# First graph step fed from the normalised x, and a reordered start, in a gated graph network on 8 cores

### What is the reference?

```python
h = jnp.maximum(_layernorm(x, axis=-1), 0.0)
x = x + _L0_gnn_ref(h, adj, weight, w_ih, w_hh, b_ih, b_hh)

def _L0_gnn_ref(x, adj, weight, w_ih, w_hh, b_ih, b_hh):
    A = (adj != 0).astype(x.dtype)
    h = x
    for i in range(3):
        m = jnp.einsum('bnd,de->bne', h, weight[i])
        aggr = jnp.einsum('bst,bsd->btd', A, m)
        h = _gru_cell(aggr, h, w_ih, w_hh, b_ih, b_hh)
    return h
```

### What was edited?

For the first step of every set the nodes of the product with A are taken straight from the normalised x: ScalarE applies the relu to it and writes the high half (`take_first_nodes_high`), and for sets 0, 2 and 3 writes the relu in f32 as well, from which GpSimd subtracts the high half (`first_nodes_low`); for set 1 VectorE makes the low half (`second_nodes_low`). The turning of the halves and their copies out of PSUM are gone from these steps. The high half of the first state is written by ScalarE from PSUM in one more activation (`take_first_high`) and no longer by VectorE.

In the start, the pack of gate weights comes in two transfers: `w_hh` and the biases, and behind set 1 of x the weights of the folds. The folds of steps 0 and 1 come after the turning of set 0, into banks A and F, the five matmuls of `stay_awake` go, and the fold of step 2 moves from the end of the first step into the step of set 1 that is the fourth in `ORDER`, into bank D. Set 1's first step has a list of its own, `step_of_second`. On VectorE the statistics of set 1 come before the folded weights, and its aggregation behind the adjacency of set 0.

```diff
--- before.py
+++ after.py
@@ -33,7 +33,8 @@
 
 GRU, ROWS, COLS, PROJ = (stage * SETS for stage in range(4))
 
-GRU_PACK = dict(gnn_weight_T=STEPS * P, wih_T=3 * P, whh_T=3 * P, b_ih=3, b_hh=3)
+GRU_PACK = dict(whh_T=3 * P, b_ih=3, b_hh=3, gnn_weight_T=STEPS * P, wih_T=3 * P)
+STATE_COLS = 3 * P + 6
 PACK = dict(L1_Wa=P + 2, L2_Wa=P + 2, L1_W_T=P, L2_W_T=P, Wqkv_T=3 * P, bqk=2, Wo_T=P, Wff1_T=DFF,
             bff1=DFF // P, Wff2_T=DFF, ln1_g=1, ln1_b=1, bv=1)
 ROW_PACK = dict.fromkeys(("bo_row", "ln1_g_row", "ln1_b_row", "b2_row", "ln2_g_row", "ln2_b_row"), P)
@@ -173,15 +174,19 @@
     sem = mk.sem
     gru_pack = mk.sb("gru_pack", [P, sum(GRU_PACK.values())])
     gp = unpack(gru_pack[:], GRU_PACK)
+    folds_in = sem("folds_in")
     gru_in, pack_in, rows_in = sem("gru_in"), sem("pack_in"), sem("rows_in")
     ident_ready, marks_ready, select_ready = sem("ident_ready"), sem("marks_ready"), sem("select_ready")
     own_row, early_sigmoid = mk.sb("own_row", [P, BLOCKS_OF_PAIR]), mk.sb("early_sigmoid", [P, G])
     fold_mm, high, gates_ready, scores_mm, scores_ready, rest_ready = (
         sem(n) for n in ("fold_mm", "high", "gates_ready", "scores_mm", "scores_ready", "rest_ready"))
-    fold_b = (banks["A"], banks["B"], banks["B"])
+    fold_b = (banks["A"], banks["F"], banks["D"])
 
     def load_gates(sp):
-        sp.dma_start(gru_pack[:], io["gru_pack"]).then_inc(gru_in, 16)
+        sp.dma_start(gru_pack[:, 0:STATE_COLS], io["gru_pack"][:, 0:STATE_COLS]).then_inc(gru_in, 16)
+
+    def load_folds(sp):
+        sp.dma_start(gru_pack[:, STATE_COLS:], io["gru_pack"][:, STATE_COLS:]).then_inc(folds_in, 16)
 
     def load_rest(sp):
         sp.dma_start(w["pack"][:], io["pack"]).then_inc(pack_in, 16)
@@ -232,7 +237,7 @@
             nc.tensor.matmul(bank[:], w["identb"][:], w["identb"][:].unsqueeze(1).broadcast_to([P, G, P]), start=True, stop=True)
 
     def fold_gates(pe, steps):
-        pe.wait_ge(gru_in, 16)
+        pe.wait_ge(folds_in, 16)
         for l in steps:
             nc.tensor.matmul(fold_b[l][:, 0:3 * P], gp["gnn_weight_T"][:, l * P:(l + 1) * P], gp["wih_T"],
                              start=True, stop=True).then_inc(fold_mm, 1)
...
@@ -297,7 +302,7 @@
 
 
 
-def gated_graph(nc, mk, io, w, x_sb, adj, norm, wt, banks):
+def gated_graph(nc, mk, io, w, x_sb, adj, norm, wt, first_nodes, banks):
 
 
 
...
@@ -324,6 +331,17 @@
     def number(t, k, s):
         return (t * STEPS + k) * STREAMS + s
 
+    def first_b(m):
+        return hn_b[1] if m == 1 else r_b[m % 2]
+
+    def halved_by_pool(m):
+
+        return (0, 2, 3).index(m) + 1
+
+    def turned_before(t, k, s):
+
+        return (t * (STEPS - 1) + k - 1) * STREAMS + s
+
     def following(t, k, s):
         c = number(t, k, s) + 1
         return ORDER[c] if c < len(ORDER) else None
@@ -345,6 +363,7 @@
         nodes_in(0)
         wt.load_gates(sp)
         nodes_in(1)
+        wt.load_folds(sp)
         edges_in(0)
         edges_in(1)
         wt.load_rest(sp)
@@ -358,7 +377,7 @@
 
             if m >= STREAMS:
                 pe.wait_ge(r_ready, last_step(m - STREAMS))
-            turn_z(nc, pe, norm, w, GRU + m, r_b[m % 2])
+            turn_z(nc, pe, norm, w, GRU + m, first_b(m))
 
         def stay_awake(m, times):
             pe.wait_ge(r_ready, last_step(m))
@@ -388,18 +407,26 @@
             c = number(t, k, s)
             if (t, k, s) == (0, 0, 0):
                 pe.wait_ge(wt.gates_ready, 1)
-            folding = (t, k, s) == (0, 1, 0)
-            for part, ready in ((0, hi_ready), (1, lo_ready)):
-                pe.wait_ge(ready, c + 1)
-                for g in range(G):
-                    inst = nc.tensor.transpose(turn_b[s][part][:, graph(g)], split[s][:, part, graph(g)], w["ident16"][:])
-                inst.then_inc(nodes_mm, 1)
+            folding = (t, k) == (0, 1)
+            for part in range(2):
+                if k > 0:
+                    pe.wait_ge((hi_ready, lo_ready)[part], (turned_before(t, k, s) if part == 0 else c) + 1)
+                    for g in range(G):
+                        inst = nc.tensor.transpose(turn_b[s][part][:, graph(g)], split[s][:, part, graph(g)],
+                                                   w["ident16"][:])
+                    inst.then_inc(nodes_mm, 1)
+                elif part == 0:
+                    pe.wait_ge(first_ready, t * STREAMS + s + 1)
+                else:
+                    pe.wait_ge(lo_ready, c + 1)
                 if part == 0 and not folding:
                     product(r_b[s], w["whh"], 0, split[s], ALL[:2], start=True)
             if k == STEPS - 1 and s == 1:
                 to_features((t + 1) * STREAMS)
-            if folding:
+            if folding and s == 0:
                 wt.fold_scores(pe, r_b[s])
+            elif folding:
+                wt.fold_gates(pe, range(2, STEPS))
             else:
                 product(r_b[s], w["whh"], 0, split[s], ALL[2:])
             if c > 0:
@@ -408,9 +435,12 @@
                 pe.wait_ge(A_ready, t * STREAMS + s + 1)
                 after(pe, x_ready, (t - 1) * STREAMS + s + 1)
             if (t, k) == (0, 0):
-                pe.wait_ge(wt.gates_ready, (2, STEPS + 1)[s])
+                pe.wait_ge(wt.gates_ready, 2)
             for part in range(2):
-                pe.wait_ge(nodes_ready, 2 * c + part + 1)
+                if k > 0:
+                    pe.wait_ge(nodes_ready, 2 * turned_before(t, k, s) + part + 1)
+                else:
+                    pe.wait_ge((first_nodes_hi, first_nodes_lo)[part], t * STREAMS + s + 1)
                 for g in range(G):
                     inst = nc.tensor.matmul(agg_b[s][:, graph(g)], nodes[s][:, part, graph(g)],
                                             graphs_of(A, t * STREAMS + s)[:, g],
@@ -419,9 +449,9 @@
             product(z_b[s], w["whh"], 1, split[s], ALL, start=True)
             product(hn_b[s], w["whh"], 2, split[s], ALL, start=True, stop=True)
             if folding:
-                pe.wait_ge(wt.scores_ready, 1)
+                pe.wait_ge((wt.scores_ready, wt.gates_ready)[s], (1, STEPS + 1)[s])
                 product(r_b[s], w["whh"], 0, split[s], ALL, start=True)
-            if (k, s) == (0, 0):
+            if (k, s) == (0, 0) and t > 0:
                 to_features(t * STREAMS + 1)
             pe.wait_ge(agg_hi_ready, c + 1)
             product(r_b[s], w["Wc"][:, k], 0, agg[s], ALL[:2])
@@ -429,19 +459,45 @@
             pe.wait_ge(agg_lo_ready, c + 1)
             product(r_b[s], w["Wc"][:, k], 0, agg[s], ALL[2:], stop=True).then_inc(r_mm, 1)
             product(z_b[s], w["Wc"][:, k], 1, agg[s], ALL[2:], stop=True).then_inc(z_mm, 1)
-            if (t, k, s) == (0, 0, 0):
-                pe.wait_ge(wt.gates_ready, 3)
-                wt.fold_gates(pe, range(2, STEPS))
+
+        def step_of_second():
+
+            pe.wait_ge(A_ready, 2)
+            for part in range(2):
+                pe.wait_ge((first_nodes_hi, first_nodes_lo)[part], 2)
+                for g in range(G):
+                    inst = nc.tensor.matmul(agg_b[1][:, graph(g)], nodes[1][:, part, graph(g)], graphs_of(A, 1)[:, g],
+                                            start=part == 0 and g == 0, stop=part == 1 and g == G - 1)
+            inst.then_inc(agg_mm, 1)
+            pe.wait_ge(first_hi_ready, 2)
+            product(r_b[1], w["whh"], 0, split[1], ALL[:2], start=True)
+            candidate(0)
+            pe.wait_ge(wt.gates_ready, 3)
+            product(z_b[1], w["whh"], 1, split[1], ALL[:2], start=True)
+            pe.wait_ge(first_ready, 2)
+            product(hn_b[1], w["whh"], 2, split[1], ALL[:2], start=True)
+            pe.wait_ge(lo_ready, 2)
+            product(r_b[1], w["whh"], 0, split[1], ALL[2:])
+            product(z_b[1], w["whh"], 1, split[1], ALL[2:])
+            product(hn_b[1], w["whh"], 2, split[1], ALL[2:], stop=True)
+            pe.wait_ge(agg_hi_ready, 2)
+            product(r_b[1], w["Wc"][:, 0], 0, agg[1], ALL[:2])
+            product(z_b[1], w["Wc"][:, 0], 1, agg[1], ALL[:2])
+            pe.wait_ge(agg_lo_ready, 2)
+            product(r_b[1], w["Wc"][:, 0], 0, agg[1], ALL[2:], stop=True).then_inc(r_mm, 1)
+            product(z_b[1], w["Wc"][:, 0], 1, agg[1], ALL[2:], stop=True).then_inc(z_mm, 1)
 
         def run():
             wt.wake(pe)
             pe.wait_ge(wt.ident_ready, 8)
-            wt.fold_gates(pe, range(0, 1))
-            wt.stay_awake(r_b[0], 5)
             to_features(0)
-            wt.fold_gates(pe, range(1, 2))
+            wt.fold_gates(pe, range(0, 2))
+            step(0, 0, 0)
+            to_features(1)
+            step_of_second()
             for t, k, s in ORDER:
-                step(t, k, s)
+                if (t, k) != (0, 0):
+                    step(t, k, s)
                 if k == 0 and s == 0 and t > 0:
                     to_nodes(t * STREAMS - 1)
                 if k == STEPS - 1 and s == 1:
@@ -454,40 +510,69 @@
         return parts
 
```

(88 more changed lines are left out.)

### What did one profiled run look like?

How to read it: one execution, slowest core, us unless ns; L and a number is a source line. 1 busy time by engine, 2 the same in 40 slices (tenths; PEclk the granted TensorE clock), 3 DMA queues, 4 the chain that set the end, 5 groups by cost and what they waited for, 6 DMA issues and landing times.

```text
span 232.0 us, 5912 instructions; the slowest of 8 cores (229.7 to 232.0 us)
## 1 busy us (share of the span) xinstructions
PE 207.5 (89%) x2304; PEld 133.0 (57%) x2304; DVE 186.8 (81%) x564; ACT 145.2 (63%) x312; POOL 69.5 (30%) x69
## 2 busy tenths in 40 slices
PE   7989999999999887779899999978989999999960
PEld 3444544565444455558785666645656766876760
DVE  3699999898889697688888997866766689778883
ACT  4146566666666565888978767487645466556650
POOL 4012232322275742111123210099800120130262
PEclk9999999999999999999999999999999999999996
DMA  5980000000000000000000032120000000000112
GB/s 135 296 263 24 0 0 0 3 1 0 3 0 1 0 3 0 0 0 3 3 0 3 1 93 70 48 71 3 3 6 3 3 4 3 0 1 3 45 58 77
DMA packets 4251, 7.13 MB, mean 31 GB/s; under 512 B 640, under 2 KB 2432, under 8 KB 4096
## 3 DMA queue, kind: packets, MB, share of 16 engines
q1 hardware_dynamic: 4224, 6.76, 10.1%
HBM read 4.14 MB, written 1.05 MB: 22 GB/s over the span
## 4 chain that ended last, share of the span: by engine, by line
PE 54%; DVE 25%; ACT 7%; issue 6%; DMA 3%; POOL 3%; DVEq 1%; SPq 0%; POOLq 0%
PE bankG L1548 3%; PE bankF L1311 3%; DMA wt_gru_pack<-in_gru_pack 3%; DVE norm_stats L121 2%; DVE norm_z L156 2%; PE bankH L1548 2%; DVE gru_state L581 2%; DVE gru_kept L575 2%; PE bankH L1322 2%; PE bankD L376 2%; PE bankA L1196 2%; DVE h L156 2%; DVE gru_split L508 2%; PE bankE L376 2%; PE bankA L376 1%
## 5 line engine op out<-in xcount | busy, mean ns | idle before, releaser
L145 POOL TENSOR_TENSOR norm_rstd<-norm_vareps,minus_half 128x4 f32<-128x4 f32 x16 | 16.4, 1023 | 52.8 <-DVE norm_vareps L131 52.8
L598 POOL TENSOR_TENSOR gru_zh<-gru_z,gru_state 128x512 f32<-128x512 f32 x8 | 10.2, 1270 | 24.7 <-ACT gru_z L481 24.7
L156 DVE TENSOR_SCALAR norm_z<-x_sb,norm_mv,norm_rstd 128x128 f32<-128x128 f32 x48 | 15.0, 374 | 0.5 <-POOL norm_rstd L145 0.5
L121 DVE BATCH_NORM_STATS2 norm_stats<-x_sb 128x6 f32<-128x128 f32 x64 | 13.9, 279 | 1.6 <-DMA x_sb<-in_x 1.4
L145 POOL TENSOR_TENSOR ffn_norm_rstd<-ffn_norm_vareps,minus_half 128x4 f32<-128x4 f32 x4 | 4.1, 1024 | 30.0 <-DVE ffn_norm_vareps L131 30.0
L1468 POOL TENSOR_TENSOR ffn_rstd<-ffn_vareps,minus_half 128x4 f32<-128x4 f32 (+1 forms) x5 | 4.9, 980 | 19.1 <-DVE ffn_vareps L1673 19.0
L1548 PE MATMUL bankG<-pack,ffn_hidden 128*128 128x128 f32 x80 | 10.0, 280 | 0.5 <-ACT ffn_hidden L1581 0.5
L478 ACT ACTIVATE gru_r<-bankD,b_rz 128x512 f32<-128x512 f32 x6 | 4.1, 687 | 9.9 <-PE bankD L376 9.9
L1548 PEld LDWEIGHTS bankG<-pack,ffn_hidden 128*128 128x128 f32 x80 | 9.6, 191 | 1.2 <-DVE ffn_y L1653 0.9
L598 POOL TENSOR_TENSOR gru_zh<-gru_z,gru_first 128x512 f32<-128x512 f32 x4 | 5.1, 1266 | 17.2 <-ACT gru_z L481 17.2
L1311 PE MATMUL bankF<-attn_probs,v 128*17 128x128 f32 x256 | 10.1, 276 | 0.0
(11 more groups left out here) (387 smaller groups left out, 773.1 us busy)
## 6 DMA issues: line engine op xcount, KB each, us to landing
pack<-in_pack SPq DMA_DIRECT2D x1, 1030.5 KB, 10.4
x_sb<-in_x SPq DMA_DIRECT2D x4, 256.0 KB, 9.7
adj<-in_adj SPq DMA_DIRECT2D x4, 256.0 KB, 10.1
attn_turned<-barred SPq DMA_DIRECT2D x8, 96.0 KB, 2.1
out<-ffn_xo SPq DMA_DIRECT2D x3, 256.0 KB, 2.0
wt_gru_pack<-in_gru_pack SPq DMA_DIRECT2D x1, 579.0 KB, 6.7
attn_turned<-barred SPq DMA_DIRECT2D x8, 64.0 KB, 2.0
row_pack<-in_row_pack SPq DMA_DIRECT2D x1, 384.0 KB, 12.8
```

The lines of the kernel that those rows point to most:

```text
L121: nc.vector.bn_stats(norm.stats[i % 2][:, g, :], x[:, graph(g)])
L145: nc.gpsimd.tensor_tensor(norm.rstd[s][:], norm.vareps[s][:], w["minus_half"][:], ALU.pow).then_inc(norm.rstd_ready, 1)
L156: nc.vector.tensor_scalar(z[:, graph(g)], x[:, graph(g)], norm.mv[s][:, g, 0:1], norm.rstd[s][:, g:g + 1], ALU.subtract, ALU.mult).then_in ...
L598: nc.gpsimd.tensor_tensor(zh[s][:], z[s][:], h_of(k, s)[:], ALU.mult).then_inc(zh_ready, 1)
```

### How fast was the old version?

| what | value |
|---|---|
| time, median of 3 | 233.64 us |
| the profiled execution's own time | 233.75 us |
| its span on the slowest core | 232.0 us |
| spans of the 8 cores | 229.7 to 232.0 us |
| busy: TensorE matmul, VectorE, ScalarE, GpSimd | 207.5, 186.8, 145.2, 69.5 us |
| granted TensorE clock, mean of each core | 0.991 to 0.995 |
| chain that ended last: TensorE, VectorE, ScalarE, issue | 54%, 25%, 7%, 6% |

### Did it help?

Slower: a run takes 1.5% more time than it did.

| what | before | after |
|---|---|---|
| time, median | 233.53 us | 236.95 us |
| ratio, 95% interval | | 1.0153 [1.0136, 1.0171] |
| spans of the 8 cores | 229.7 to 232.0 us | 234.0 to 235.2 us |
| TensorE busy, slowest core | 207.5 us | 205.3 us |
| GpSimd busy, slowest core | 69.5 us | 72.9 us |

The medians are over all executions, some of which (one of the four of the kernel before, at 251.99 us) ran in a slower state with a lower clock on some cores; the ratios and their intervals leave those out.

A forecast was written before the change was run, and what follows sets the result against it. It took a loop through VectorE, ScalarE and TensorE, each in fixed order, to set the pace, not one engine. Sum: 233.6 - 0.8 + 0.5 + 2.2 - 0.9 = 234.6 us, range 231.7 to 236.6 us.

The forecast's parts named there:

- GpSimd's low half: Turn 1, first steps of sets 2 and 3: GpSimd's subtraction for the nodes' low half comes late, costing 2 x 1.1 us.
- The start: First step: first r sigmoid from 17.35 to about 15.8 us, gru_kept only 20.65 to about 19.8 us; 0.8 us gained.
- ScalarE's extra activation: Turn 1: one more activation of 0.6 us ahead of the copy at 44.03 us delays it, 0.5 us lost.
- the wait: Turn 1: product with A ends its low part near 50.1 instead of 49.0 us; VectorE and TensorE wait behind it.
- the give-back: Turning saved on TensorE (about 0.9 us) and the copy saved on VectorE return perhaps 0.9 us.

### Why the prediction missed

The prediction was 234.6 us, slightly slower, with a range to 236.6 us; 236.95 us came. The direction and its first reason were right. Two steps failed: the sum had nothing for the third fold, which cost 1.27 us, and it took 1.3 us net for GpSimd's low half, which cost 2.37 us.

The main cause of the slower kernel is GpSimd's low half for sets 2 and 3; the largest single error of the prediction is the third fold. A step below runs from the start of one `gru_state` to the next, on the mean of the cores; `gru_kept` is VectorE's product (1 - z) * n, which the new state waits for.

- **The start: right in kind and nearly in size.** It said the first r sigmoid would come about 1.5 us earlier and VectorE's `gru_kept` only 0.8 us, since the folded weights of step 1, the low half of set 1 and the other weights now stand ahead of it. The sigmoid came 1.23 us and the state 0.66 us earlier. The 0.66 us is from one execution of each kernel, and over seven kernels with this start the first state's time spread by 0.56 us; a kernel with the new start alone, with one fold left out, took 232.79 us, ratio 0.9978 [0.9962, 0.9994]. It didn't expect that VectorE's making of set 1's low half would take 0.40 us longer beside GpSimd (1.09 instead of 0.69 us, read from the timeline).
- **ScalarE's extra activation: right.** It gave 0.5 us for the one activation more ahead of the copy of the aggregate. With that copy on VectorE again, the step concerned was 0.49 us shorter (5.97 instead of 6.46 us).
- **GpSimd's low half: the wait right, a second path missing, the give-back far too large.** It said 2 x 1.1 us lost and 0.9 us given back by the turning and copying saved. The wait was as said: from the start of the z sigmoid to the end of the product with A it took 3.60 instead of 2.45 us, 1.15 us more. But the low half costs 2.37 us net (0.85, 1.45 and 0.07 us over three steps) and not 1.3 us. With the first steps of sets 2 and 3 as before, the kernel took 234.03 us instead of 236.95, and the steps were 2.86 us shorter, 2.37 of them GpSimd's and 0.49 ScalarE's. With the low half still made but not awaited, the kernel took 235.66 us and 1.91 us of the steps came back; with it not made at all, 234.28 us and 2.61 us. So the loss was 2.61 us where the prediction had 2.2, and the saved turning and copying gave back 2.61 - 2.37 = 0.24 us where it had 0.9. The 0.70 us between the two runs is the path that it lacked: GpSimd's subtraction holds up VectorE's normalising, one part of which took 1.19 us instead of 0.34 us.
- **The third fold: missing from the sum.** The fold of step 2 left the start and entered the loop; the prediction followed TensorE and VectorE only up to the first `gru_kept` and let the rest inherit the gain. In fact the fold's halving (1.1 us on VectorE) took the place of the halving of the hidden weights, and that (1.06 us) went on into the next step of VectorE, which already held statistics and normalising without a gap. That step grew by 1.27 us. Without the fold, and with the hidden weights halved where they were before, it was 5.44 us again, and the kernel took 235.85 us.

Sum: 233.53 - 0.66 + 1.27 + 0.49 + 2.37 = 237.0 us, against 236.95 measured. Put into the prediction's sum, the missing 1.27 us and the 1.07 us by which 1.3 net fell short of 2.37 account for nearly all of its error of 2.35 us.

What is shown: the cost of the fold with its halving, of the low half as a whole, and of ScalarE's activation, each by a run without it. That the fold costs through VectorE and not through TensorE is read from the timelines. That the rest of the start's gain, 1.23 to 0.66 us, is lost in VectorE's list ahead of the first `gru_kept` is read from the timeline alone, where that list has no idle time from 16.51 us on.

### What carries over to other kernels?

Here, in a loop of several engines with fixed orders, taking operations off TensorE, the busiest engine, did not pay, since what replaced them came later: ask when the replacement's engine can begin, not only how long it works, and which other engine it holds up. When one-time work is moved out of a start, follow it to the step where it lands and on through what it displaces; here a step of VectorE with no gap in it charged the addition in full. The time from one step's state to the next, averaged over the cores, separated a cause of half a microsecond here that the times of the whole kernel didn't.

### What did the runs show of the hardware?

An operation of GpSimd can hold one of VectorE until it has ended. In the changed kernel on its slowest core, GpSimd multiplies from 48.59 to 49.86 us and subtracts from 49.83 to 50.97 us. VectorE's first two norm_z (f32, 128x128, SBUF to SBUF) and the operation ahead of them, from narrow windows of its timeline:

```profile
48.64 0.68 DVE L613 SCALAR_TENSOR_TENSOR x_sb<-bankA,x_sb 128x512 f32<-128x512 f32 x1
49.23 0.71 DVE L157 TENSOR_SCALAR norm_z<-x_sb,norm_mv,norm_rstd 128x128 f32<-128x128 f32 x1
...
49.87 1.19 DVE L157 TENSOR_SCALAR norm_z<-x_sb,norm_mv,norm_rstd 128x128 f32<-128x128 f32 x1
```

The first ends at 49.94 us, 0.08 us behind the multiplication, the second at 51.06 us, 0.09 us behind the subtraction, and undisturbed ones take 0.34 us. Not every operation is held: `x_sb`, with one of its inputs in PSUM, ran inside the same multiplication and took its usual 0.68 us. GpSimd's own operations were no longer than elsewhere, 1.27 and 1.14 us. The Trainium skill, SBUF — State Buffer, Who interferes with whom, says that the two engines take their shared port pair as an exclusive lock for a whole instruction, and that `tensor_scalar` can be of the kind that needs it; the trace agrees in that norm_z ended only behind each operation of GpSimd, and the run without the subtraction, with four norm_z in 1.49 us instead of 2.34 us, bears it out. The same section has an operation of VectorE with two inputs in SBUF contend with GpSimd's reads; the trace agrees there too: `gru_split` with both inputs in SBUF took 1.09 us, from 18.84 to 19.93 us, while GpSimd worked until 19.39 us, against 0.69 us elsewhere.

The Trainium skill, Perfetto Trace Analysis, GPSIMD Engine Instruction, says to treat the reported spans of GpSimd as unreliable. Here the reported ends of the subtraction fit what followed to a tenth of a microsecond: TensorE took up the low half at 51.03 us, 0.06 us behind the end at 50.97 us.
